# Moving the expert scaling to ScalarE and the causal mask to GpSimd in an eight-core, twelve-layer kernel, with a new load order and new issue tables

## The chip, the cores and the metric

The kernel runs on the 8 cores of one Trainium2 chip. Each core works alone on four of 32 sequences; there is no exchange between cores. The metric is the device time of the slowest core in microseconds, median of the runs taken.

The names of the engines in the profile: PE is TensorE (PEld its weight loads), DVE VectorE, ACT ScalarE, POOL GpSimd, and SP (SyncE) issues the transfers.

## The reference, cut to what matters

A stack of layers is applied to sequences of 256 tokens with 128 features each: attention with rotary embedding, soft-capped scores and a causal mask (layer a); a LoRA mixture (f1); attention without a mask (b); a LoRA mixture (f2); a delta rule (d, s, r); a latent attention with a mixture of experts (g1); a gated recurrence (h); and the g layer once more (g2). Every layer adds to the running value x. Two places matter here, in the kernel's own terms:

```
a:  p[h] = exp(CAP * tanh(score[h] / (sqrt(8) * CAP)))     key by query, 16 heads
    p[h] = p[h] * causal                                   zero where the key is later than the query
    out  = (p[h] . v) / sum of p[h]
g:  gate = softmax(xm . Wg)                                per token over 8 experts
    x    = x + sum over e of gate[e] * (xm . We[e])        8 experts, each 128 by 128
```

## The kernel before

A core takes its four sequences as four "lanes" (0 to 3). A lane has two PSUM banks and its own buffers. Each layer is written once per lane and engine as a generator, and every `yield` cuts it into steps. The function `run` (L1456) lets the lanes advance one step at a time in the order that the string `ORDER[engine]` (L93 to L116) gives: a digit is a lane, and its next step on this engine is issued. So the instruction order of each engine is fixed by its table, over all four lanes, and an instruction whose semaphore isn't there yet holds up everything behind it on that engine, whatever the lane. The number behind a `yield` is the step's place in its layer; the tables were made from such numbers and from costs, outside this file.

The places that the change touches:

- **Loads at the start** (`_(sp)`, L1465 to L1480). SP issues in this order: tokens of lane 0, first constants, tokens of lane 1, first weights, the rotation tables (`TURN_CONSTS`, 1184 columns or 592 KB, L1473), tokens of lanes 2 and 3 (L1474), the other constants, columns, rows and weights. Lane by lane, PE turns the tokens (L532), DVE copies them (L537), PE and ACT take the norm (L344 to L361), and DVE writes the normed tokens (L382). The rotation tables are first read by DVE at L591.
- **Causal mask** (a_layer, L628 to L636). Of 16 heads, ACT takes the Tanh one by one (L502) and the Exp four by four (L509). For each four ("quad"), DVE multiplies the masked part of the four heads, 128 by 1024 elements, with a triangle of ones (L636). `pe_attend` waits for the quad's mask (L464) before it multiplies the quad with the values (L486). ACT reuses a ring of 8 heads (L499), so head 8 waits for the first quad to be through PE.
- **GpSimd** has little to do: it clears buffers at the start, splits the keys into parts in the layers a and b (`pool_split_k`, L407 and L410), and sums pairs of heads in layer b (L822).
- **Experts** (g_layer, L1183 to L1208 on PE, L1226 to L1237 on ACT, L1316 to L1329 on DVE). A tile of 128 tokens takes two rounds of four experts, so a lane has 4 rounds per g layer, and there are 32 rounds on a core (4 lanes, 2 layers). In a round PE multiplies (L1191) into the lane's second bank, and DVE scales the four experts by their gates, 128 by 512 elements in one instruction (L1323). The next round's product waits for that, since it goes to the same bank. `GATED_ON_DVE` is (0, 1, 2, 3): DVE takes all four rounds, and the ACT branch issues nothing. After the second round of a tile DVE adds its two halves (L1329), so PE turns and sums only four blocks per tile (L1206; before them, in g2, it adds x itself, L1201). A "turn" is a matrix product with the identity, issued by the program as one instruction and seen in the trace as two.

In g2 the turned sum goes through ACT (L1431) to the output store.

Of the kernel before, what the change touches and what calls it, by code (L numbers as in the profile page):

```python
# [26 lines left out]
P = 128  # L27
# [20 lines left out]
GATED_ON_DVE = (0, 1, 2, 3)  # L48
# [38 lines left out]
def once(names):  # L87
# [6 lines left out]
    pe=("01010123200100123113022132230303003121001201200000102012010200000231111100120012220020223101100111103212"  # L94
        "31223121111222231111320101220123332222223100233210323010101221002103333313233123323333333232320300000000"
        "00000100111331101110110310310311031010320000203202130221020221002012202102120201010111111020011120121210"
        "21032311323030323123232332321332023321110232022013231320032210322131302003332231030213132133233131232133"
        "33321211211323322230000303002222233000003000301030110301003010301010301111330133031011212221012101211101"
        "22021212212212102320123123232221212032123323212332133123332023300301233032033230321301330131100013322033"
        "02130102330013312111200012101213321323232201123210203322100333022223300013101323113223111232332031100002"  # L100
        "0232033211031303103101310332211221200323112332132123223232333333"),
    act=("01011020100102301201313221322320200333010013012012010012012020120021010120032121213112312312312123230011"
        "23012211002230031312302020102211333303032331212333332023300003030300100101100101013011311120021212102100"
        "22020212222113020323013200321100303011330202003313211322313122131131112112232302203233222322321333132033"
        "33033300303002031111131112202222220100002333311333131102000232200020100110000013313231012203102011111121"
        "22222222221131330123222333333333330010033303211111322222303313323"),
    dve=("01230100010110010100210011311220232011222333322223333303210021012331201012102110002001000301111101122220"
        "00222221101200003120101013111212323220000000000000010010031023101323113231323132121313111111113332232222"
        "22322222232232323232300033033030303030303033030333333310110001011110111112021201102002002020100202020200"
        "20122000111230111312302211131111111111310330302333230212300203000222222200220233122202220010233311001111"  # L110
        "33310302331113013133333313233023331121223222112222211223120020013302200033020320332332113113310131131030"
        "10103020232020022220031032023302113101131011110000031132331132323212233222123302001212110123022333332330"
        "33022033232201131312123220000121301000133323320200213113301311013101001302013220203220032102121201213031"
        "313113331313231321222222122322323332333333333"),
    pool=("0210011223330011220000100130301111222112223322333333"),
    sp=("00001111222233330000111102222133233300001010111212222233333310021233"))  # L116
# [42 lines left out]
    pool_pairs=[("b_summed", HEADS // 2)],  # L159
    dve_heads=[("a_masked", QUADS), ("b_row_max", HEADS)],  # L160
    pe_experts=[("g1_experts", 2 * TT), ("g2_experts", 2 * TT)],
    act_gated=[("g1_gated", 2 * TT - len(GATED_ON_DVE)), ("g2_gated", 2 * TT - len(GATED_ON_DVE))],
    dve_joined=[("g1_joined", TT), ("g2_joined", TT)],
    dve_gated=[("g1_scaled", len(GATED_ON_DVE)), ("g2_scaled", len(GATED_ON_DVE))],
# [11 lines left out]
def build(nc, x_in, weights, columns, rows, consts, out):  # L176
# [11 lines left out]
    with ctx:  # L188
# [60 lines left out]
        def lane_of(lane):  # L249
# [189 lines left out]
            def pe_attend(pe, at, L, causal):  # L439
                for m in range(QUADS + 1):  # L440
# [98 lines left out]
            def a_layer(e, eng):  # L539
# [46 lines left out]
                if eng == "dve":  # L586
# [41 lines left out]
                    tri = K("causal")[:, 0:P].unsqueeze(1).unsqueeze(1).broadcast_to([P, 4, TT, P])  # L628
                    for quad in range(QUADS):
                        yield 25 + 4 * quad + 4  # L630
                        if quad == 0:
                            e.wait_ge(consts_in, 32)
# [8 lines left out]
                if eng == "pool":  # L641

                    yield 0
                    e.memset(QX.rearrange("p h t -> p (h t)").bitcast(F32), 0.0).then_inc(sem("a_q_cleared"), 1)
                    yield from pool_split_k(e, 14, L, 32)
                if eng == "sp":
                    yield from sp_spread(e, 18, L, KV_A)
# [456 lines left out]
            def g_layer(e, eng, L, ready):  # L1104
# [104 lines left out]
                if eng == "act":  # L1209
# [16 lines left out]
                    for r in range(2 * TT):  # L1226
                        if r in GATED_ON_DVE:
                            continue
# [408 lines left out]
```

## Time and profile before

| what | us |
|---|---|
| median of 3 runs (591.2 to 593.6) | 592.6 |
| the profiled execution | 593.3 |
| its span on the slowest core, core 2 (first to last instruction) | 591.5 |
| spans of the 8 cores | 582.3 to 591.5 |
| PE busy of that span | 488.5 |
| DVE busy | 406.6 |
| ACT busy | 290.2 |
| POOL busy | 68.3 |

The profiled execution is one of the kind that the runs measure; 1.8 us of its time lie outside the span. Busy times are of the slowest core, and all times below count from its first instruction. The stages of the four lanes overlap: lane 0 is in the g1 layer while lane 3 is still in s.

### The profile page before, as it was taken

How to read it: one execution, taken by the hardware profiler on the slowest of the kernel's cores; microseconds unless marked ns; L12 is line 12 of the kernel's file. 1: busy time of each engine (PE TensorE's matmuls, PEld its weight loads, DVE VectorE, ACT ScalarE, POOL GpSimd, SP SyncE). 2: the span in 40 equal slices, each digit the busy share in tenths (PEclk: the TensorE clock that was granted, in tenths of full speed). 3: DMA queues.
4: the chain of work that ended last, by engine and by line, in shares of the span. 5: the costliest groups of instructions: out<-in, count | busy, mean ns of one | idle time of the engine just before them, and what ended most of it. 6: DMA issues, size and time to landing. Idle time of an engine off the chain costs nothing.

```text
span 591.5 us, 15260 instructions; the slowest of 8 cores (582.3 to 591.5 us)
## 1 busy us (share of the span) xinstructions
PE 488.5 (83%) x6648; PEld 327.4 (55%) x6648; DVE 406.6 (69%) x925; ACT 290.2 (49%) x566; POOL 68.3 (12%) x60
## 2 busy tenths in 40 slices
PE   5857779957797989777678798899998997998985
PEld 2423445633443445455457566676766675886663
DVE  4783345879673835775527437599979599999974
ACT  2569999841566586641231031112367796642020
POOL 8130000110156443100000000000000000000000
PEclk9967989996799999995956587899998999899999
DMA  8554000081405001202101100000000000000001
GB/s 186 185 136 99 2 1 2 21 172 31 101 2 110 2 4 21 37 6 41 22 4 23 21 3 3 2 3 1 1 0 0 2 1 1 0 1 2 0 1 35
DMA packets 34015, 18.98 MB, mean 32 GB/s; under 512 B 19164, under 2 KB 32668, under 8 KB 33244
## 3 DMA queue, kind: packets, MB, share of 16 engines
q1 hardware_dynamic: 33948, 18.00, 13.8%
q8 instruction: 52, 0.85, 0.6%
q14 instruction: 15, 0.12, 0.1%
HBM read 11.18 MB, written 6.72 MB: 30 GB/s over the span
## 4 chain that ended last, share of the span: by engine, by line
PE 35%; DVE 25%; ACT 18%; DMA 13%; issue 6%; SPq 2%; POOL 1%; DVEq 0%; ACTq 0%; POOLq 0%
PE ps L1161 6%; PE ps L906 5%; DVE bands L1124 4%; DMA bands<-q_out 4%; PE ps L486 3%; ACT arena L502 3%; ACT arena L509 2%; PE ps L1191 2%; ACT L242 2%; DVE bands L1294 2%; PE ps L1171 2%; DMA gram_out<-arena 2%; PE ps L347 2%; PE ps L456 2%; DVE bands L1114 2%
## 5 line engine op out<-in xcount | busy, mean ns | idle before, releaser
L1161 PE MATMUL ps<-bands,const_sb 128*128 128x256 f32 x256 | 68.4, 421 | 4.2 <-DVE bands L1114 4.2
L456 PE MATMUL ps<-bands 128*128 128x256 bf16 (+1 forms) x256 | 45.9, 280 | 22.5 <-ACT arena L502 11.3
L1161 PEld LDWEIGHTS ps<-bands,const_sb 128*128 128x128 f32 x256 | 53.0, 211 | 15.5 <-DVE bands L1114 5.6
L511 ACT ACTIVATE arena<-ps,eps 128x512 f32<-128x512 f32 x64 | 42.0, 683 | 27.0 <-PE ps L456 26.8
L800 DVE TENSOR_REDUCE arena<-ps 128x2 f32<-128x512 f32 x64 | 41.4, 685 | 13.8 <-PE ps L753 13.2
L906 PE MATMUL ps<-arena,bands 32*32 32x16 f32 (+1 forms) x1984 | 36.3, 207 | 17.0 <-issue 10.0
L906 PEld LDWEIGHTS ps<-arena,bands 32*32 32x32 f32 x1984 | 29.2, 131 | 33.8 <-issue 24.8
L822 POOL TENSOR_TENSOR arena<-arena 128x512 f32<-128x512 f32 x32 | 40.4, 1282 | 54.0 <-PE ps L486 41.7
L456 PEld LDWEIGHTS ps<-bands 128*128 128x128 bf16 x256 | 18.7, 102 | 48.7 <-ACT arena L502 20.1
L1191 PE MATMUL ps<-w_sb,arena 128*128 128x512 f32 x64 | 34.7, 625 | 4.9 <-DVE bands L1323 3.2
L636 DVE TENSOR_TENSOR arena<-arena,const_sb 128x1024 f32<-128x1024 f32 x16 | 19.3, 1223 | 26.6 <-ACT arena L509 26.6
L984 DVE COPY arena<-ps 128x32 f32<-128x32 f32 x60 | 11.0, 186 | 37.6 <-PE ps L906 37.4
L1124 DVE TENSOR_TENSOR bands<-VX,ps 128x2048 f32<-128x2048 f32 x16 | 36.5, 2281 | 0.2
L486 PE MATMUL ps<-arena,VX 128*32 128x256 f32 (+1 forms) x512 | 35.1, 377 | 1.7 <-DVE arena L636 1.5
L1114 DVE TENSOR_TENSOR bands<-arena,ps 128x2048 f32<-128x2048 f32 x16 | 35.8, 2282 | 0.6 <-PE ps L1153 0.4
L1171 PEld LDWEIGHTS ps<-const_sb,bands 128*128 128x128 f32 x256 | 31.6, 192 | 4.3 <-issue 1.9
L347 PE MATMUL ps<-arena,const_sb 128*128 128x256 f32 x88 | 31.9, 452 | 2.5 <-ACT arena L367 1.6
L1171 PE MATMUL ps<-const_sb,bands 128*128 128x128 f32 x256 | 32.9, 277 | 1.0 <-DVE bands L1294 1.0
L753 PE MATMUL ps<-bands 128*128 128x256 bf16 x128 | 26.4, 306 | 7.9 <-DVE arena L800 4.0
L502 ACT ACTIVATE arena<-ps 128x384 f32<-128x384 f32 x64 | 28.0, 513 | 3.8 <-PE ps L456 3.5
L906 PE MATMUL ps<-bands 32*32 32x32 f32 (+1 forms) x1504 | 25.5, 223 | 4.1 <-issue 3.8
L1323 DVE TENSOR_TENSOR bands<-ps,small 128x512 f32<-128x512 f32 x32 | 22.0, 686 | 8.5 <-PE ps L1191 8.4
(268 smaller groups left out, 968.2 us busy)
## 6 DMA issues: line engine op xcount, KB each, us to landing
bands<-q_out SPq DMA_DIRECT2D x8, 384.0 KB, 5.5
w_sb<-weights_dram SPq DMA_DIRECT2D x1, 2284.0 KB, 16.1
q_out<-arena SPq DMA_DIRECT2D x8, 192.0 KB, 2.2
bands<-k_out SPq DMA_DIRECT2D x4, 384.0 KB, 5.8
q_out<-arena SPq DMA_DIRECT2D x8, 128.0 KB, 2.2
const_sb<-consts_dram SPq DMA_DIRECT2D x1, 768.0 KB, 9.7
k_out<-arena SPq DMA_DIRECT2D x4, 192.0 KB, 2.3
const_sb<-consts_dram SPq DMA_DIRECT2D x1, 592.0 KB, 8.6
```

Of the source, the lines that this page charges most:

```text
L347: pe.matmul(half(3), K("mean"), sq, start=True, stop=True).then_inc(sem(ph + "variance"), 1)
L456: ins = pe.matmul(ps[:, BANK, t * SEQ:(t + 1) * SEQ - lo], KX[:, hk, t * P:(t + 1) * P], QX[:, h, lo:SEQ], start=True, stop=True)
L486: ins = pe.matmul(ps[STRIP * g:STRIP * (g + 1), BANK + 1, (where - 2) * SEQ + lo:(where - 1) * SEQ], lhs, rhs, start=(i == 0 and t == 0 an ...
L502: act.activation(PR[:, n % RING, 0:width], scores, ACT.Tanh, scale=scale / CAP).then_inc(sem(L + "capped"), 1)
L511: act.activation(PR[:, n % RING, 0:width], scores, ACT.Exp, scale=scale, bias=ZERO)\
L800: e.tensor_reduce(neg_max[:, :, n], ps[:, BANK + n % 2, :].rearrange("p (t k) -> p t k", t=TT), AX_X, ALU.max, negate=True).then_inc(sem(" ...
L906: ins = pe.matmul(out[two], lhs[two], rhs[two], skip_group_check=True, **flags)
L1114: return eng_.tensor_tensor(products[t].rearrange("p (d h g) -> p d h g", h=HEADS, g=HEADS), q_tok[:, t].rearrange("p h d -> p d h").unsqu ...
L1124: return eng_.tensor_tensor(products[t].rearrange("p (g h d) -> p g h d", g=HEADS, h=HEADS), scores[:, t].rearrange("p h g -> p g h").unsq ...
L1161: ins = e.matmul(half(t), K("ident"), products[t][:, d * SEQ:(d + 1) * SEQ], start=(k == 0 and d == 0), stop=(d == HD - 1), skip_group_che ...
L1171: ins = e.matmul(half(1)[:, t * P:(t + 1) * P], products[t][:, n * P:(n + 1) * P], K("ident"), start=(t == 0 and n == 0), stop=(n == sums ...
L1191: e.matmul(ps[:, BANK + 1, :], xn[:, t * P:(t + 1) * P], W("g_e", quad * 4 * P, (quad + 1) * 4 * P), start=True, stop=True)\
```

## The change

The scaling of the experts goes from DVE to ACT, in four instructions of 128 by 128 elements per round in place of one of 128 by 512, each with the token's gate as its scale. The addition of two halves goes away, and PE turns and sums all eight blocks of a tile: four of them right behind each round's successor. The causal mask goes from DVE, in quads, to GpSimd, in pairs of heads (128 by 512 elements, 8 per lane); PE waits for two pairs where it waited for a quad. The tokens of lanes 2 and 3 are loaded ahead of the rotation tables. All five tables are new. The digits of each fit the new steps of its engine: 8 more per lane on POOL and on ACT, 4 more on PE, 16 fewer on DVE, as many on SP.

```
-GATED_ON_DVE = (0, 1, 2, 3)
...
-    dve=("01230100010110010100210011311220232011222333322223333303210021012331201012102110002001000301111101122220"
...
-    pool=("0210011223330011220000100130301111222112223322333333"),
-    sp=("00001111222233330000111102222133233300001010111212222233333310021233"))
...
+    dve=("01201300011120100000101002121222110122312222333332333333333010101300201010210100111101012200202111022220200"
...
+    pool=("210300112200311002321010002112112222333300331331220000001100331121122112222233333333"),
+    sp=("00001121221233330000111120222132333300000011111122222233333321120033"))
...
                     i = m - 1
-                    if causal:
-                        pe.wait_ge(*after(L + "masked", m))
-                    else:
-                        pe.wait_ge(*after(L + "summed", 2 * m))
+                    pe.wait_ge(*after(L + ("masked" if causal else "summed"), 2 * m))
...
@@ a_layer, dve
-                    for quad in range(QUADS):
-                        yield 25 + 4 * quad + 4
...
-                        e.wait_ge(*after("a_exp", 4 * (quad + 1) // EXP_HEADS))
-                        n = 4 * quad % RING
-                        v = PR[:, n:n + 4, :].rearrange("p j (t k) -> p j t k", t=TT)[:, :, :, 0:P]
-                        e.tensor_tensor(v, v, tri, ALU.mult).then_inc(sem("a_masked"), 1)
@@ a_layer, pool
                     yield from pool_split_k(e, 14, L, 32)
+                    for pair in range(HEADS // 2):
+                        yield 25 + 2 * pair + 2
+                        e.wait_ge(*after("a_exp", (2 * pair + 1) // EXP_HEADS + 1))
...
+                        n = 2 * pair % RING
+                        v = PR[:, n:n + 2, :].rearrange("p j (t k) -> p j t k", t=TT)[:, :, :, 0:P]
+                        e.tensor_tensor(v, v, tri, ALU.mult).then_inc(sem("a_masked"), 1)
@@ g_layer, pe
                             else:
-                                wait_gated(r - 1)
+                                e.wait_ge(*after(L + "gated", r))
                             e.matmul(ps[:, BANK + 1, :], xn[:, t * P:(t + 1) * P], W("g_e", quad * 4 * P, (quad + 1) * 4 * P), start=True, stop=True)\
                                 .then_inc(sem(L + "experts"), 1)
-                        if r and r % 2 == 0:
-                            yield 41.3 + 1.5 * r
-                            t = r // 2 - 1
-                            e.wait_ge(*after(L + "joined", t + 1))
+                        if r:
+                            yield 40 + 1.5 * r
+                            if r == 2 * TT:
+                                e.wait_ge(*after(L + "gated"))
+                            t = (r - 1) // 2
...
                             for n in range(4):
-                                block, other = gated[:, 2 * t, n, :], K("ident")
+                                block, other = gated[:, r - 1, n, :], K("ident")
@@ g_layer, act
                     for r in range(2 * TT):
-                        if r in GATED_ON_DVE:
-                            continue
                         yield 41 + 1.5 * r
...
                         e.wait_ge(*after(L + "experts", r + 1))
                         for n in range(4):
@@ g_layer, dve
-                    for r in range(2 * TT):
...
-                            e.tensor_tensor(gated[:, r, :, :], ps[:, BANK + 1, :].rearrange("p (e f) -> p e f", e=4),
-                                            small[:, 3, 4 * r:4 * r + 4].unsqueeze(2).broadcast_to([P, 4, P]), ALU.mult).then_inc(sem(L + "scaled"), 1)
-                        if r % 2:
...
-                            e.tensor_tensor(gated[:, r - 1, :, :], gated[:, r - 1, :, :], gated[:, r, :, :], ALU.add).then_inc(sem(L + "joined"), 1)
@@ _(sp)
             sp.dma_start(w_sb[:, 0:first_n], weights[:, 0:first_n]).then_inc(first_weights_in, 16)
-            sp.dma_start(const_sb[:, first_k:turn_k], consts[:, first_k:turn_k]).then_inc(turn_consts_in, 16)
             for _, load_tokens, _, _ in lanes[2:]:
                 load_tokens(sp)
+            sp.dma_start(const_sb[:, first_k:turn_k], consts[:, first_k:turn_k]).then_inc(turn_consts_in, 16)
```

## Rows read from the trace of the kernel before

**Rows 1.** Busy time by stage: us, then PE, PEld, DVE, ACT, POOL, PEclk, DMA, GB/s

```profile
47.00:120.00 73.00, 60.56 (x684) 35.45 (x684) 41.11 (x105) 68.63 (x120) 3.25 (x4) 0.94 0.09 23
...
380.00:440.00 60.00, 56.33 (x510) 44.16 (x499) 51.67 (x94) 17.45 (x35) 0.00 (x0) 1.00 0.00 1
440.00:497.00 57.00, 51.37 (x242) 36.76 (x240) 46.70 (x90) 44.84 (x85) 0.00 (x0) 0.97 0.00 1
...
540.00:568.00 28.00, 24.00 (x135) 18.79 (x135) 27.83 (x38) 4.21 (x9) 0.00 (x0) 1.00 0.00 1
568.00:592.00 24.00, 17.05 (x94) 11.62 (x93) 12.43 (x30) 3.60 (x10) 0.00 (x0) 0.99 0.08 23
```

**Rows 2.** Groups by line: what, count | busy us, mean ns | idle before, releasers

```profile
L822 POOL TENSOR_TENSOR arena<-arena 128x512 f32<-128x512 f32 x32 | 40.4, 1282 | 54.0 <-PE ps L486 41.7 <-ACT arena L511 12.3
...
L1323 DVE TENSOR_TENSOR bands<-ps,small 128x512 f32<-128x512 f32 x32 | 22.0, 686 | 8.5 <-PE ps L1191 8.4
...
L636 DVE TENSOR_TENSOR arena<-arena,const_sb 128x1024 f32<-128x1024 f32 x16 | 19.3, 1223 | 26.6 <-ACT arena L509 26.6
...
L486 PEld LDWEIGHTS ps<-arena,VX 128*32 128x32 f32 x512 | 12.7, 112 | 14.6 <-issue 7.8 <-DVE arena L636 2.2 <-POOL arena L822 1.2
...
L1329 DVE TENSOR_TENSOR bands<-bands 128x512 f32<-128x512 f32 x16 | 11.0, 684 | 0.7
```

**Rows 3.** Busy time of line L1323 alone by stage: us, DVE, PEclk, DMA, GB/s

```profile
380.00:440.00 60.00, 5.49 (x8) 1.00 0.00 1
440.00:497.00 57.00, 5.46 (x8) 0.97 0.00 1
...
540.00:568.00 28.00, 3.46 (x6) 1.00 0.00 1
```

**Rows 4.** Groups by line, ScalarE instructions that bound the new one

```profile
L1370 ACT ACTIVATE bands<-bands,col_sb 96x256 f32<-96x256 f32 x8 | 4.4, 593 | 0.4
...
L1225 ACT ACTIVATE small<-small,eps 128x16 f32<-128x16 f32 x8 | 2.4, 305 | 22.1 <-DVE small L1310 22.1
```

**Rows 5.** Chain of work that ended last: start us, us, what (x instructions)

```profile
430.78 1.10 ACT bands L1370 x2
...
581.91 0.70 DVE bands L1323
...
582.65 1.12 PE ps L1191 x2
...
586.59 0.70 DVE bands L1329
...
587.82 0.91 PE ps L1206 x8
```

**Rows 6.** Timeline of the start: start us, us, engine, line, instruction, idle before

```profile
2.71 0.43 SPq L1473 DMA_DIRECT2D const_sb<-consts_dram  x1
...
11.19 0.91 ACT L361 ACTIVATE arena<-arena,eps 128x256 f32<-128x256 f32 x2
...
11.70 1.11 PE L532 MATMUL ps<-const_sb,x 128*128 128x128 f32 x4 [1.05 <-DMA x<-x_dram_in]
...
12.43 0.85 DVE L537 COPY x<-ps 128x256 f32<-128x256 f32 x2 [5.28 <-PE ps L532]
...
13.19 0.75 DVE L382 TENSOR_TENSOR arena<-ps,arena 128x256 f32<-128x256 f32 x2
...
16.41 0.41 DVE L591 TENSOR_TENSOR arena<-ps,const_sb 32x256 f32<-32x256 f32 x1 [2.48 <-ACT arena L572]
...
37.40 1.98 DVE L393 CAST arena<-arena 128x256 bf16<-128x256 f32 x1
37.40 2.49 POOL L410 TENSOR_TENSOR arena<-arena 32x256 bf16<-32x256 f32 x1 [1.43 <-ACT arena L402]
```

**Rows 7.** Transfers by issue: what, queue, count, KB each, us to landing

```profile
const_sb<-consts_dram SPq DMA_DIRECT2D x1, 592.0 KB, 8.6
```

**Rows 8.** Line L393 alone on DVE: duration in ns, min/median/max

```profile
L393 DVE CAST arena<-arena x8: 275/290/1984, 26.0 to 179.9; 128x256 bf16<-128x256 f32 x8
```

More of the change, by code:

```diff
@@ L93 @@
 ORDER = dict(
[L94 to L106, printed above, removed]
@@ L107 @@
-    dve=("01230100010110010100210011311220232011222333322223333303210021012331201012102110002001000301111101122220"
[L108 to L114, printed above, removed]
@@ L1127, in value_products @@
                         v_tok[:, t].rearrange("p d g -> p g d").unsqueeze(2).broadcast_to([P, HEADS, HEADS, HD]), ALU.mult)
-                def wait_gated(r):
-                    on_dve = sum(i <= r for i in GATED_ON_DVE)
-                    if r in GATED_ON_DVE:
-                        e.wait_ge(*after(L + "scaled", on_dve))
-                    else:
-                        e.wait_ge(*after(L + "gated", r + 1 - on_dve))
                 if eng == "pe":
@@ L1189, in g_layer @@
                             else:
[L1190 removed]
+                                e.wait_ge(*after(L + "gated", r))
                             e.matmul(ps[:, BANK + 1, :], xn[:, t * P:(t + 1) * P], W("g_e", quad * 4 * P, (quad + 1) * 4 * P), start=True, stop=True)\
                                 .then_inc(sem(L + "experts"), 1)
[L1193 to L1196 removed]
+                        if r:
[3 more added lines that the diff above has]
+                            t = (r - 1) // 2
                             token_tile = half(0)[:, t * P:(t + 1) * P]
[L1198 to L1199 removed]
+                            if L == "g2_" and r % 2 == 1:
+                                if r == 1:
                                     e.wait_ge(*after("g2_sum"))
[L1201 removed]
+                                e.matmul(token_tile, x[:, t * P:(t + 1) * P], K("ident"), start=(r == 1), stop=False, skip_group_check=True)
                             for n in range(4):
[L1203 removed]
+                                block, other = gated[:, r - 1, n, :], K("ident")
                                 if L == "g2_":
                                     block, other = other, block
[L1206 to L1207 removed]
+                                ins = e.matmul(token_tile, block, other, start=(L == "g1_" and r == 1 and n == 0),
+                                               stop=(r % 2 == 0 and n == 3), skip_group_check=True)
                     ins.then_inc(sem(L + "mixed"), 1)
@@ L1226, in g_layer @@
                     for r in range(2 * TT):
-                        if r in GATED_ON_DVE:
-                            continue
                         yield 41 + 1.5 * r
-                        if r == min(set(range(2 * TT)) - set(GATED_ON_DVE)):
+                        if r == 0:
                             e.wait_ge(*after(L + "gate"))
@@ L1315, in g_layer @@
                     e.tensor_tensor(tile(3), tile(2), by_token(stat[:, 2, :]), ALU.mult).then_inc(sem(L + "gate"), 1)
-                    for r in range(2 * TT):
-                        k = sum(i < r for i in GATED_ON_DVE)
-                        if r in GATED_ON_DVE:
-                            yield 41 + 1.5 * r
-                            if k == 0:
-                                e.wait_ge(*after(L + "gate"))
-                            e.wait_ge(*after(L + "experts", r + 1))
-                            e.tensor_tensor(gated[:, r, :, :], ps[:, BANK + 1, :].rearrange("p (e f) -> p e f", e=4),
-                                            small[:, 3, 4 * r:4 * r + 4].unsqueeze(2).broadcast_to([P, 4, P]), ALU.mult).then_inc(sem(L + "scaled"), 1)
-                        if r % 2:
-                            yield 41.9 + 1.5 * r
-                            wait_gated(r - 1)
-                            wait_gated(r)
-                            e.tensor_tensor(gated[:, r - 1, :, :], gated[:, r - 1, :, :], gated[:, r, :, :], ALU.add).then_inc(sem(L + "joined"), 1)
                     if L == "g2_":
```

39 lines of the change are left out of this document (26 added, 13 removed).

## The prediction, made before the change was run

> **What bounds the kernel now.** I read the busy times by stage first, since one average over twelve layers hides that the bound changes [rows 1]. The reader is to see four things there. From 47 to 120 us, the attention of layer a, ACT works 68.63 of 73 us: it is the bound, and DVE with 41.11 us has room. From 380 to 440 us, where the lanes pass through g1, PE works 56.33 of 60. From 440 to 497 us, g1 of the late lanes beside h of the early ones, PE works 51.37 of 57, and ACT has 44.84 us of work already. From 540 to 568 us, in g2, DVE works 27.83 of 28 us, and PE only 24.00. After that the machine empties: from 568 us on neither is full, and what is left is the chain of the last lane.
>
> Second come the groups by line, for the prices [rows 2], and the share of the scaling in each stage [rows 3]. Third is the chain of waits, for what the last lane does when nothing else runs [rows 5]. Fourth is the timeline of the start [rows 6]. The sum goes against the profiled execution, 593.3 us (span 591.5 and 1.8 around it); the median of the runs is 0.7 lower.
>
> **The price of a scaling on ACT.** DVE needs 0.686 us for a round [rows 2]. The trace of before has no ACT instruction of 128 by 128 with a scale per partition. The nearest are smaller, 128 by 16 at 0.305 us, and larger, 96 by 256 with scale and bias per partition at 0.593 [rows 4]. 128 columns lie 47% of the way from 16 to 256, which makes 0.44 us. Two of the larger ones in a row take 1.10 us [rows 5], so a successor adds 0.08 less than its own time, and a round of four is 0.44 + 3 x 0.36 = 1.52 us. Ends: 0.305 + 3 x 0.225 = 0.98 and 0.593 + 3 x 0.51 = 2.1. I take 1.5, since both nearest rows fit one line. In all, ACT gets 32 x 1.52 = 49 us, and DVE loses 22.0 + 11.0 us of scaling and joining [rows 2].
>
> **The price of turning eight blocks.** Four blocks, eight instructions in the trace, take 0.91 us [rows 5]. There is one more such group for every two rounds: 16 groups, 14.6 us of PE.
>
> **Stage by stage.**
>
> - Start. DVE takes the copies of lanes 2 and 3 ahead of the norm of lane 0: it stands idle for 5.28 us until PE has turned these tokens, which land at 11.70, and the norm runs only at 13.19 [rows 6]. Its input comes from ACT, which begins L361 at 11.19 and takes two of them in 0.91, so the first is there at about 11.65. With tokens ahead of the 592 KB of tables and a DVE table that begins 0,1,2,0,1,3 (only lane 2's copy stands before the norms of lanes 0 and 1), the norm can start 1.5 us earlier. The tables were issued at 2.71 and took 8.6 us to land, at 11.3 [rows 6, 7]; behind 256 KB more that is hardly a microsecond after 11.70, and their first reader starts at 16.41. So moving them costs nothing, with 4 us of cover; without it the whole front would wait for them. I take -1.5, from -2 (ACT's table also brings lane 0's second half of the norm forward) to 0, where lane 2's later load is late all the same.
> - Mask. The 19.3 us that DVE loses [rows 2] are worth nothing between 47 and 120 us, because ACT is the bound there [rows 1]. A pair on GpSimd costs about 1.28 us, by the sum of pairs in layer b, which has the same shape; a quad thus waits 2.56 where it took 1.22, so 1.3 more. PE's weight loads stood waiting for a mask for 2.2 us in all [rows 2], so mostly ACT, with other lanes' work, hides it. The last quad of the last lane has no such cover: +1.3. The lower end is 0; five quads exposed would be +6.6. On POOL, masks wait for an Exp, and behind them stand the key splits: in its new table lane 3's second split comes after seven masks, the last of them lane 2's first. SP's store of lane 3's keys waits for that split. ACT is full with the other lanes then, so I cost it at nothing; once ACT runs dry there, a mask or two in front of it cost 1.3 each.
> - The shared port. DVE's cast L393 took 1.98 us where its median is 0.290, while GpSimd's subtraction, begun in the same moment, took 2.49 [rows 6, 8]: the two engines can block each other. The new masks bring 32 chances for that. The Trainium skill ("SBUF — State Buffer", "Who interferes with whom") says that a DVE instruction with two SBUF inputs or in a 2-port mode and a GpSimd instruction that reads SBUF hold a shared port exclusively, so that the later one waits for the whole of the other; the cast's row agrees in kind. By the rows I add nothing to the sum: DVE has 32 us to spare in that stage, and over 50 once the masks are gone [rows 1, 2]. The end where wide instructions do meet on the last lane is a rival below.
> - 380 to 440 us. 8 rounds fall here [rows 3], so 4 more groups on PE: 56.33 + 3.6 = 59.9 of 60 us. DVE falls to 43, which helps only where PE waited for it. +1.5, from 0 to +3.6.
> - 440 to 497 us. 8 rounds again: ACT gets 8 x 1.52 = 12.2 and stands at 57.0 of 57 us, PE at 55.0. A stage with one in-order queue this full doesn't keep its length, as each scaling waits for its product with h steps of other lanes queued behind it, and PE and DVE wait for those. Rounds can slip to where ACT has room. +4, from 0 to +12.2.
> - 540 to 568 us. 6 rounds and 2 joins go from DVE: 3.46 + 2 x 0.684 = 4.8 of 27.83 us. PE gets 3 groups, 24.00 + 2.7 = 26.7 of 28, so it takes over as the bound. At the 94% that it reached from 380 to 440, 26.7 us of work fill the stage just as now. -1.5, from -4.8 to 0.
> - The last lane. From scaling to scaling it now takes 0.70 + 1.12 + about 0.09 of issue = 1.91 us [rows 5]; with ACT 1.52 + 1.12 + 0.09 = 2.73. From the first scaling to the end of the fourth: 3 x 1.91 + 0.70 = 6.43 now, 3 x 2.73 + 1.52 = 9.71 then. From the join's start at 586.59 to L1206 at 587.82 another 1.2 us go away: the join itself and x's own turn behind it, which now stands a round earlier. Net 9.71 - 6.43 - 1.2 = +2.1; with the ends of the price -0.1 to +4.4.
>
> The sum: -1.5 + 1.3 + 0 + 1.5 + 4 - 1.5 + 2.1 = +5.9, so 599.2 against the profiled execution and 598.5 against the median: 1.0% slower. All ends together give 585.7 to 619. The new tables reorder steps everywhere, which no row prices; they are one reason for the even case below.
>
> **Rivals.**
>
> - Faster: the end of the kernel is set by DVE alone. For it: 27.83 of 28 us from 540 to 568. Against: PE is close behind and gets more work. It decides if PE fills over 97% of its time there; then 4.8 go there and 1.5 at the start, the tail costs nothing at the lower end of ACT's price, and the other stages stay: 592.6 - 6.4 = 586.2. Chance 0.19.
> - Much slower: ACT is the new bound from 440 to 497 us. For it: 57.0 of 57 us by the sum above. Against: 17.45 of 60 us in the stage before, to which rounds may move. It decides if a scaling stands behind the h steps of another lane more often than not; the stage then grows by the whole 12.2 in place of 4: 606.7. Chance 0.14.
> - GpSimd and DVE lock each other out in layer a. By the pair of 37.40 us, a wide DVE instruction loses up to 1.7 us [rows 6, 8]. If two wide ones of each lane's next layer meet a mask, that is 3.4 us on the last lane: 601.9. Chance 0.05. The Trainium skill's page named above leads to this case.
> - Even: the costs are covered by the slack that a fresh table finds, or don't arise since the transfers of lanes 2 and 3 land no earlier and rounds move to free places. PE has 17% of its span idle in the mean (488.5 of 591.5 busy). 592.6 within 3. Chance 0.20.
>
> **How the numbers follow.** The forecast's case, 595.6 to 604, has 0.42. With a measurement that can tell about 0.5%, faster is below 589.6: 0.19. Within is 0.20. Slower is 0.42 + 0.14 + 0.05 = 0.61. The range leaves out the last of either end: 587 to 611, where the low end holds most of the faster case and the high end most of the ACT case, but not all its bounds at once.
>
> **What would show it.** The norm of lane 0 on DVE at about 11.7 us. 32 masks of about 1.28 us on POOL, and ACT over 90% busy from 47 to 120 us as before. 128 scalings of 0.44 us on ACT, ACT at 90% or more where h and g1 overlap. PE near 98% from 380 to 440 us, and over 94% in g2, with DVE well below 90%. A round of the last lane of 2.7 us. The prediction is wrong if ACT scales a round in 1.0 us, if PE fills g2 beyond 97%, or if the stages between 120 and 380 us, in which nothing but the order changes, move by more than 3 us: then the tables decide and not the parts.

## The result, and the profile after

The changed kernel takes 605.43 us (median of 4 runs, 602.89 to 606.86) where the kernel before, run beside it, takes 591.9. The ratio is 1.022 [1.0176, 1.0265]: 13.5 us slower by the medians, 13.0 by the ratio. Times here and below are medians of all runs, while ratios, and the us worked out from them, are those of the runs in the faster of the program's two states, so the two can differ by about 2 us. The profiled execution took 602.89 us; its span is 601.1 us, on core 5.

The busy times by stage of the changed kernel, cut as in [rows 1], with the other stages too; the columns are us, PE, PEld, DVE, ACT, POOL, PEclk, DMA, GB/s:

```profile
0.00:47.00 47.00, 30.20 (x102) 16.49 (x102) 27.45 (x90) 25.14 (x54) 18.47 (x18) 0.77 0.68 170
47.00:120.00 73.00, 60.95 (x642) 33.90 (x642) 17.77 (x75) 65.60 (x113) 38.45 (x33) 0.89 0.08 20
120.00:240.00 120.00, 98.32 (x864) 48.62 (x864) 79.35 (x196) 63.64 (x122) 43.34 (x38) 0.89 0.27 54
240.00:380.00 140.00, 112.76 (x3588) 80.55 (x3588) 79.85 (x241) 42.52 (x97) 5.03 (x5) 0.72 0.10 17
380.00:440.00 60.00, 57.63 (x775) 46.91 (x775) 43.27 (x81) 25.61 (x63) 0.00 (x0) 1.00 0.01 2
440.00:497.00 57.00, 54.73 (x284) 41.88 (x282) 40.38 (x76) 51.41 (x109) 0.00 (x0) 1.00 0.00 1
...
540.00:568.00 28.00, 26.33 (x157) 21.45 (x155) 22.74 (x35) 13.11 (x33) 0.00 (x0) 1.00 0.00 1
```

The same view of the kernel before, for the stages that [rows 1] leave out:

```profile
0.00:47.00 47.00, 29.57 (x102) 16.27 (x102) 29.22 (x85) 25.70 (x55) 20.83 (x19) 0.88 0.66 170
...
120.00:240.00 120.00, 100.47 (x898) 51.03 (x902) 80.28 (x218) 66.75 (x135) 41.75 (x36) 0.91 0.26 52
240.00:380.00 140.00, 110.18 (x3816) 82.01 (x3812) 76.55 (x217) 36.98 (x84) 2.49 (x2) 0.73 0.10 17
```

Read ACT first, the bound from 47 to 120 us. The first 240 us hold no expert, so its work in them should be the same. Before it did 25.70 + 68.63 + 66.75 = 161.1 us of work by then [rows 1], after 25.14 + 65.60 + 63.64 = 154.4. The missing 6.7 us are not yet done: 3.5 of them are the Exp of layer b, of whose 64 instructions 57 have run by 240 us where it was 63, and most of the rest is norms. Of ACT's work, 5.5 us more turn up from 240 to 380. The late stages look as forecast: PE at 96% from 380 to 440 and 94% in g2, DVE down from 27.83 to 22.74 us there, ACT at 90% from 440 to 497. The early one does not quite: ACT falls from 94% to just under 90% between 47 and 120 us, where over 90% was forecast.

The groups by line that answer to [rows 2] (what, count | busy us, mean ns | idle before, releaser):

```profile
L1220 ACT ACTIVATE bands<-ps,eps,small 128x128 f32<-128x128 f32 x128 | 48.0, 457 | 19.7 <-PE ps L1177 11.9
...
L815 POOL TENSOR_TENSOR arena<-arena 128x512 f32<-128x512 f32 x32 | 40.3, 1280 | 69.0 <-PE ps L479 51.9
L638 POOL TENSOR_TENSOR arena<-arena,const_sb 128x512 f32<-128x512 f32 x32 | 40.0, 1273 | 42.0 <-ACT arena L502 41.9
```

A scaling on ACT took 0.457 us and a mask on GpSimd 1.273, against 0.44 and 1.28 in the working. The end of the chain of waits, to be laid beside [rows 5] (start us, us, what):

```profile
590.19 1.52 ACT bands L1220 x4
591.71 0.04 issue
591.75 1.14 PE ps L1177 x2
...
592.91 1.51 ACT bands L1220 x4
...
597.19 1.17 PE ps L1193 x8
```

A round of the last lane takes 592.91 - 590.19 = 2.72 us, forecast 2.73. The start, beside [rows 6], as the timeline shows it (start us, us, engine, line):

```profile
10.73 0.50 ACT L357 ACTIVATE arena<-arena,eps 128x256 f32<-128x256 f32 x1
...
11.27 0.42 DVE L378 TENSOR_TENSOR arena<-ps,arena 128x256 f32<-128x256 f32 x1
```

Lane 0's norm runs on DVE at 11.27 in place of 13.19 us. So nearly every part does locally what it should, and the kernel is 13.5 us slower.

**Where the time is lost, by lane.** The view of one line gives, behind the durations, the first and the last start over the four lanes. The line that adds the delta rule to x runs just before a lane enters g1. Here it is for the slowest core of each run: before, after, and then two experiments that are told below, h_early and f_mask:

```profile
L1102 DVE TENSOR_TENSOR x<-x,arena x4: 424/424/426, 307.0 to 412.8; 128x256 f32<-128x256 f32 x4
```

```profile
L1095 DVE TENSOR_TENSOR x<-x,arena x4: 424/424/427, 310.3 to 425.1; 128x256 f32<-128x256 f32 x4
```

```profile
L1100 DVE TENSOR_TENSOR x<-x,arena x4: 424/425/426, 305.7 to 414.4; 128x256 f32<-128x256 f32 x4
```

```profile
L1099 DVE TENSOR_TENSOR x<-x,arena x4: 424/426/426, 315.8 to 420.9; 128x256 f32<-128x256 f32 x4
```

The last lane reaches the first expert layer at 425.1 us where it was 412.8: 12.3 us late. No scaling on ACT, of any lane, starts before 413.2 us. For the steps between I gave each instruction its lane by its place in the engine's issue order, and took the mean over the 8 cores. Lane 3, ends of the steps, in us later than in the kernel before:

| kernel | first scores | a done | b done | at g1 (r done) | h done | g2 gates | output |
|---|---|---|---|---|---|---|---|
| (before, at us) | 58.2 | 123.3 | 249.8 | 407.9 | 520.8 | 574.0 | 583.3 |
| after | +16.4 | +18.0 | +31.0 | +15.1 | +14.9 | +10.6 | +13.1 |
| u_mask | +16.7 | +18.9 | +32.3 | +14.6 | +14.2 | +9.9 | +12.5 |
| u_key | +18.1 | +19.3 | +32.4 | +15.5 | +15.2 | +10.9 | +13.5 |
| u_scale | +16.7 | +18.6 | +31.1 | +16.2 | +21.7 | +25.1 | +27.0 |
| u_all | +16.0 | +18.6 | +32.1 | +18.8 | +24.7 | +28.3 | +30.2 |
| x_turn4 | +17.5 | +18.1 | +31.5 | +13.8 | +12.5 | +8.0 | +10.6 |
| x_act1 | +17.3 | +19.0 | +32.3 | +14.8 | +14.8 | +9.2 | +9.4 |
| f_mask | +0.3 | +9.3 | +8.6 | +8.8 | +8.8 | +9.0 | +9.0 |
| f_turn8 | 0.0 | +0.2 | -0.5 | +0.4 | +3.4 | +6.7 | +5.9 |
| f_act | +0.1 | +0.2 | -0.3 | +1.4 | +14.5 | +18.2 | +22.4 |
| f_both | +0.6 | +0.4 | -0.3 | +2.5 | +16.8 | +22.9 | +25.2 |
| f_tok | -1.6 | -1.5 | -1.3 | -0.6 | -0.8 | -0.8 | -0.8 |
| h_early | +0.3 | +0.1 | -0.4 | +3.5 | +2.7 | -1.7 | +0.9 |

In the changed kernel lane 3 is 15.1 us late at g1 and 13.1 at the end: through all of the experts it loses nothing more. Lanes 1 and 2 reach g1 18.6 and 17.7 us late as well, lane 0 only 4.3. That is the reading the experiments had to test.

### The profile page after: what moved, and what is told of

Same layout as the page of the kernel before. It is cut to its first block, busy times and chain, and to the rows that moved or that the text cites. A ratio compares the mean times of both kernels' runs of the same rounds, so it can differ in the third digit from the quotient of the medians.

```text
span 601.1 us, 15593 instructions; the slowest of 8 cores (595.3 to 601.1 us)
## 1 busy us (share of the span) xinstructions
PE 508.4 (85%) x6776; PEld 342.2 (57%) x6776; DVE 357.2 (59%) x861; ACT 334.9 (56%) x694; POOL 105.3 (18%) x92
## 3 DMA queue, kind: packets, MB, share of 16 engines
q1 hardware_dynamic: 33948, 18.00, 13.8%
## 4 chain that ended last, share of the span: by engine, by line
PE 52%; DVE 18%; ACT 14%; DMA 7%; issue 5%; SPq 2%; POOL 1%; DVEq 0%; ACTq 0%
PE ps L1147 7%; PE ps L899 6%; PE ps L479 5%; PE ps L1177 4%; DVE bands L1107 3%; PE ps L1157 3%; PE ps L1193 3%; DMA bands<-q_out 3%; PE ps L343 3%; PE ps L452 3%; ACT arena L495 2%; PE ps L340 2%; PE ps L1325 2%; DVE bands L1117 2%; ACT arena L502 2%
## 5 line engine op out<-in xcount | busy, mean ns | idle before, releaser
L1147 PE MATMUL ps<-bands,const_sb 128*128 128x256 f32 x256 | 63.2, 399 | 3.3 <-DVE bands L1107 2.9
L452 PE MATMUL ps<-bands 128*128 128x256 bf16 (+1 forms) x256 | 47.2, 283 | 18.7 <-ACT arena L495 8.8
L1220 ACT ACTIVATE bands<-ps,eps,small 128x128 f32<-128x128 f32 x128 | 48.0, 457 | 19.7 <-PE ps L1177 11.9
L1147 PEld LDWEIGHTS ps<-bands,const_sb 128*128 128x128 f32 x256 | 50.0, 200 | 13.2 <-DVE bands L1107 5.2
L638 POOL TENSOR_TENSOR arena<-arena,const_sb 128x512 f32<-128x512 f32 x32 | 40.0, 1273 | 42.0 <-ACT arena L502 41.9
L899 PE MATMUL ps<-arena,bands 32*32 32x16 f32 (+1 forms) x1984 | 32.6, 201 | 13.7 <-issue 8.5
L899 PEld LDWEIGHTS ps<-arena,bands 32*32 32x32 f32 x1984 | 26.3, 120 | 27.1 <-issue 18.9
L479 PE MATMUL ps<-arena,VX 128*32 128x256 f32 (+1 forms) x512 | 36.4, 397 | 3.2 <-POOL arena L638 3.2
L899 PE MATMUL ps<-bands 32*32 32x32 f32 (+1 forms) x1504 | 27.0, 229 | 8.1 <-issue 6.3
L378 DVE TENSOR_TENSOR arena<-ps,arena 128x256 f32<-128x256 f32 x20 | 8.4, 421 | 37.4 <-ACT arena L357 37.4
## 6 DMA issues: line engine op xcount, KB each, us to landing
w_sb<-weights_dram SPq DMA_DIRECT2D x1, 2284.0 KB, 16.4
```

What stands on the lines that cost most here:

```text
L452: ins = pe.matmul(ps[:, BANK, t * SEQ:(t + 1) * SEQ - lo], KX[:, hk, t * P:(t + 1) * P], QX[:, h, lo:SEQ], start=True, stop=True)
L479: ins = pe.matmul(ps[STRIP * g:STRIP * (g + 1), BANK + 1, (where - 2) * SEQ + lo:(where - 1) * SEQ], lhs, rhs, start=(i == 0 and t == 0 an ...
L899: ins = pe.matmul(out[two], lhs[two], rhs[two], skip_group_check=True, **flags)
L1147: ins = e.matmul(half(t), K("ident"), products[t][:, d * SEQ:(d + 1) * SEQ], start=(k == 0 and d == 0), stop=(d == HD - 1), skip_group_che ...
L1220: ins = e.activation(gated[:, r, n, :], ps[:, BANK + 1, n * P:(n + 1) * P], ACT.Identity, bias=ZERO, scale=small[:, 3, expert:expert + 1])
```

## The experiments

Kernels f_* are the kernel before with one part of the change, its steps put into the old tables where the replaced steps began. Kernels u_* are the changed kernel with a part undone within its own tables. Kernels x_* make one suspected cost smaller by leaving work out. The last, h_early, joins the two orders.

**f_turn8**: PE turns eight blocks, DVE still scales.

```
-                        if r and r % 2 == 0:
+                        if r:
...
-                                block, other = gated[:, 2 * t, n, :], K("ident")
+                                block, other = gated[:, r - 1, n, :], K("ident")
...
-                            e.tensor_tensor(gated[:, r - 1, :, :], gated[:, r - 1, :, :], gated[:, r, :, :], ALU.add).then_inc(sem(L + "joined"), 1)
```

> The kernel before with one part alone: PE turns and sums all eight blocks of a tile, and DVE's join of the halves goes; DVE still scales, and the tables are those of before with the new steps behind the products that they follow. Theory turning (16 groups of 0.91 us are 14.6 us of work on PE, which is the bound from 380 us on): +6 to +10 us, 598 to 602, PE busy about 503 us. Rival relief (DVE loses 11.0 us of joins, and it was the bound in g2): 588 to 593. Rival tables (the parts cost little, the new order does): within 2 us of before.

Measured: 598.28 against 590.92 us, ratio 1.0108 [1.0064, 1.0152], so 6.4 us, as the turning theory had it. Lane 3 is on time at g1 (+0.4) and falls behind in h and g2 (+3.4, +6.7). In an order made for the join, PE's additional work is not covered.

**f_act**: ACT scales all rounds, DVE still joins.

```
-GATED_ON_DVE = (0, 1, 2, 3)
+GATED_ON_DVE = ()
```

> The kernel before with one part alone: ACT scales all rounds, DVE still joins and PE turns four blocks; ACT's steps stand in its old table where DVE's scalings began in the trace. Theory ACT (a round on ACT takes 1.5 us in place of 0.69, each product waits for it, and ACT gets 49 us where h keeps it busy): +3 to +6 us, 595 to 598. Rival turning (the scaling itself is free, since DVE loses 22 us of work in return): within 2 us of before. Rival tables: within 2 us of before.

Measured: 616.32 against 590.92, ratio 1.0394 [1.0328, 1.0459], so 23.3 us, far above every expectation. Its busy time by stage, columns as above:

```profile
380.00:440.00 60.00, 52.57 (x442) 41.10 (x435) 43.31 (x76) 25.11 (x61) 0.00 (x0) 0.97 0.00 1
440.00:497.00 57.00, 46.36 (x208) 32.70 (x206) 34.18 (x63) 51.16 (x107) 0.00 (x0) 0.94 0.00 1
```

Its waits in g1 and h, 440 to 520 us (who waited for whom: us in total, times, longest us):

```profile
DVE bands L1329 <- ACT bands L1235: 6.7, 4, 2.5
...
DVE bands L1410 <- ACT bands L1370: 3.9, 2, 2.9
PE ps L1191 <- ACT bands L1235: 3.8, 2, 3.3
```

Here PE drops to 46.36 of 57 us and both PE and DVE wait for ACT: the picture that the prediction drew for 440 to 497 us, and its rival of +12.2 with it. But it is the picture of this order, in which ACT's scalings stand where DVE's stood. The same view of the changed kernel has no row with a wait for a scaling.

**f_both**: the two edits above together.

> The kernel before with both parts of the expert change, ACT's scaling and PE's eight blocks, tables of before with the new steps put in. If both prices add: +9 to +14 us, 601 to 606, the most of what the change cost. If turning alone costs: as f_turn8. If the tables cost: within 3 us of before.

Measured: 617.29 against 590.92, ratio 1.0433 [1.0376, 1.049]. The whole expert part, put into the old order by hand, costs 25.6 us, nearly twice what the whole change costs and twice the forecast of +9 to +14.

**f_mask**: the masks on GpSimd in pairs.

```
-                        e.wait_ge(*after("a_exp", 4 * (quad + 1) // EXP_HEADS))
...
-                        e.tensor_tensor(v, v, tri, ALU.mult).then_inc(sem("a_masked"), 1)
...
                     yield from pool_split_k(e, 14, L, 32)
...
+                        e.wait_ge(*after("a_exp", (2 * pair + 1) // EXP_HEADS + 1))
...
+                        e.tensor_tensor(v, v, tri, ALU.mult).then_inc(sem("a_masked"), 1)
```

> The kernel before with one part alone: the causal mask on GpSimd, in pairs; POOL's new steps stand where DVE's masks began in the trace, so that lane 3's key split stays ahead of nearly all of them. Theory key split (the mask costs the change only because lane 3's split of the keys was put behind it): 592 to 595, lane 3's first scores near 60 us as before. Rival mask (pairs on GpSimd hold up PE in themselves): +3 to +7 us, 595 to 599, with PE waiting for L638's like for over 5 us.

Measured: 600.79 against 590.92, ratio 1.0148 [1.0108, 1.0189], so 0.0148 x 590.92 = +8.7 us (6.4 to 11.2 by the interval), more than either expectation. All of it arises in layer a, and nothing is added or given back later (the table above: +9.3 after a, +9.0 at the end). The waits of f_mask from 47 to 130 us, in the same form:

```profile
POOL arena L642 <- ACT arena L506: 42.0, 9, 11.5
PEld ps L483 <- POOL arena L642: 14.6, 9, 4.3
...
PE ps L483 <- POOL arena L642: 12.4, 7, 4.0
...
ACT arena L499 <- PE ps L456: 5.6, 6, 1.8
```

PE stood 12.4 us for masks, which it did for 1.5 us in this stretch before, and ACT stood 5.6 us for the scores that PE issues, where it was 2.4. ACT's busy time from 47 to 120 us, columns as above, falls below the 68.63 us of before:

```profile
47.00:120.00 73.00, 56.89 (x634) 33.47 (x635) 16.09 (x63) 64.12 (x111) 35.32 (x29) 0.91 0.06 15
```

But part of this belongs to the place and not to the mask. Between lane 3's last two masks the old table has a key split of layer b, and both masks ran beside wide instructions of DVE (casts of 1.24 us at 126.46 and at 128.54, with a median of 0.29):

```profile
125.81 1.74 POOL L642 TENSOR_TENSOR arena<-arena,const_sb 128x512 f32<-128x512 f32 x1 [1.63 <-ACT arena L506]
127.51 0.71 POOL L407 TENSOR_TENSOR arena<-arena 128x256 f32<-128x256 f32 x1
128.19 1.45 POOL L642 TENSOR_TENSOR arena<-arena,const_sb 128x512 f32<-128x512 f32 x1
```

So this quad was masked 3.83 us after its first pair began, and PE waited 3.99 us for it. The median mask here took 1.27 us. On the same core, six DVE instructions that ran beside masks took 4.6 us more than the medians of their lines. The changed kernel has the same masks, and its waits in the same stretch are:

```profile
PEld ps L479 <- POOL arena L638: 3.8, 3, 3.2
PE ps L479 <- POOL arena L638: 3.2, 2, 2.9
```

Its tables place the masks so that PE waits for few of them, and still lane 3 is later.

**u_mask, u_key, u_scale, u_all**: within the changed kernel's order, the masks go back to DVE; or lane 3's key split moves ahead of the masks on POOL and ACT; or the expert part of before comes back; or all parts of before do, with the new load order kept. The edits of u_mask and u_scale are those above in reverse; u_key changes two tables alone, ACT's in the same way as POOL's:

```
-    pool=("210300112200311002321010002112112222333300331331220000001100331121122112222233333333"),
+    pool=("210300112233001100221010002112112222333300331331220000001100331121122112222233333333"),
```

> The changed kernel with the mask undone: DVE masks quads again, POOL has no masks; new tables, with DVE's masks where the first pair of a quad began on POOL. Theory experts: 602 to 606, lane 3 earlier in layer a but the end where it was. Rival mask and split: 593 to 598. Rival tables: over 606.

> The changed kernel with three steps of lane 3 moved: the two halves of its key split ahead of the first mask on POOL, and ACT's middle part of that split ahead to match. Theory key split (lane 3's first scores come 14 us late because its split stands behind seven masks, and lane 3 ends last): lane 3's keys stored near 48 us in place of 60, its scores from about 62 us in place of 74.5 where PE's table lets them, and 596 to 601. Rival slack (lane 3's start stands late in the tables of PE and ACT as well, so the split only fills a wait): 603 to 606.

> The changed kernel with the expert part undone: DVE scales and joins, PE turns four blocks; its new tables, with DVE's steps put where ACT's scalings began in its trace. Theory experts (most of the change's +13 us is the expert part, and the new tables have already taken up what a better place can): 593 to 598. Rival mask and split (the loss is in layer a): 602 to 606, no better than the change. Rival tables (a table only suits the parts that it was made for): over 606.

> The new tables and the new load order without the parts: DVE masks, scales and joins, PE turns four blocks. Theory parts (the parts cost, the new order by itself does not): 590 to 596. Rival tables (the new order is itself the worse one): 600 or more.

Measured, against 590.5 us: u_mask 603.33, 1.0211 [1.0176, 1.0246]; u_key 603.98, 1.0213 [1.0171, 1.0254]; u_scale 618.63, 1.0472 [1.0427, 1.0517]; u_all 622.82, 1.0527 [1.0481, 1.0573]. Undoing the mask gains nothing that can be measured, and neither does the key split. In u_key the last part of lane 3's split runs at 48.7 us in place of 59.1 (mean of the cores), and its first scores are still 18.1 us late, so it is the other tables that place them late. Undoing the experts makes it 2.5% worse. In u_all the work is that of the kernel before, to the instruction but for the order, and it is the slowest of all: 32 us above before.

These four and f_act, f_both show a limit of the method. A table holds the order for one set of parts, and a part put into another's table pays for the misfit. Such a pair bounds nothing unless a run without misfit stands beside it. The expert part has one (h_early below); the mask has none, so neither the 8.7 us of f_mask nor the nothing of u_mask is its price.

**x_turn4** and **x_act1** keep the changed kernel's order and make one cost smaller, the turning on PE or the scaling on ACT. x_turn4 leaves out four of a tile's eight experts, and x_act1 three of a round's four gates, so neither computes the layer; they serve for the time alone:

```
-                            for n in range(4):
+                            for n in range(4) if r % 2 == 0 else ():
```

```
-                        for n in range(4):
...
+                        ins = e.activation(gated[:, r, :, :].rearrange("p e f -> p (e f)"), ps[:, BANK + 1, :], ACT.Identity, bias=ZERO,
+                                           scale=small[:, 3, 4 * r:4 * r + 1])
```

> The changed kernel in its own tables, with the turns of the first and third round of every lane left out (each tile sums only four of its eight experts): 16 groups of 0.89 us, 14 us, less work on PE, every wait and every step in its place. Theory turning (PE is full from 380 us on, so what it is given lengthens the kernel): 592 to 597, PE busy about 494 us. Rival ACT (the rounds' length on ACT sets the pace, PE only looks full): 602 to 606.

> The changed kernel in its own tables, with one ACT instruction of 128 by 512 for a round in place of four of 128 by 128 (one gate scales all four experts of a round, three gates are left out): a round takes about 0.75 us in place of 1.55, nearly DVE's 0.69. Theory turning: 600 to 604, only the last lane's rounds get shorter, 2 to 3 us. Rival ACT: 592 to 597.

Measured, against 593.1 us: x_turn4 602.72, 1.0167 [1.0123, 1.0211]; x_act1 601.47, 1.0137 [1.0099, 1.0176]. Taking away about 14 us of PE's turning is worth 0.5% (of 1.022, with intervals that overlap), and half of ACT's scaling 0.8% (the intervals touch). Each run gave the time that was expected if the other cost set the pace, so neither cost alone does. The larger part of the loss stays in both, and lane 3 reaches g1 13.8 and 14.8 us late, as in the changed kernel. The line view of x_act1's scaling shows how much smaller it was:

```profile
L1218 ACT ACTIVATE bands<-ps,eps,small x32: 758/777/778, 415.6 to 595.0; 128x512 f32<-128x512 f32 x32
```

**f_tok**: the kernel before with the new load order alone, its tables untouched.

```
-            sp.dma_start(const_sb[:, first_k:turn_k], consts[:, first_k:turn_k]).then_inc(turn_consts_in, 16)
...
+            sp.dma_start(const_sb[:, first_k:turn_k], consts[:, first_k:turn_k]).then_inc(turn_consts_in, 16)
```

> The kernel before with one part alone: the tokens of lanes 2 and 3 loaded ahead of the rotation tables, all tables those of before. Theory start (DVE stands at the copies of lanes 2 and 3 until 12.4 us, with the norm of lane 0 behind them): these tokens land 1 to 2 us earlier and the kernel gains 0.5 to 1.5 us, 589 to 591. Rival slack (layer a is bound by ACT and takes up any earlier start): within 0.5 us of before.

Measured: 590.2 against 593.1, ratio 0.996 [0.9937, 0.9982]. Its timeline of the start:

```profile
10.10 0.88 DVE L537 COPY x<-ps 128x256 f32<-128x256 f32 x2 [3.38 <-PE ps L532]
10.38 0.91 ACT L361 ACTIVATE arena<-arena,eps 128x256 f32<-128x256 f32 x2
...
11.32 0.76 DVE L382 TENSOR_TENSOR arena<-ps,arena 128x256 f32<-128x256 f32 x2 [0.35 <-ACT arena L361]
...
13.29 0.41 DVE L591 TENSOR_TENSOR arena<-ps,const_sb 32x256 f32<-32x256 f32 x1 [1.22 <-ACT arena L572]
```

DVE's idle time ahead of the copies falls from 5.28 us [rows 6] to 3.38, the norm moves from 13.19 to 11.32, and the first reader of the rotation tables starts at 13.29 where it was 16.41, waiting for ACT and not for the tables. This swap of two lines is the fastest kernel of the study by its ratio.

**h_early**: the decisive run. Every step that the kernel before started before 395 us keeps the old order, on all engines, with the old load order and masks on DVE. That is 595 steps on PE, 349 on ACT and 515 on DVE, and the whole tables of POOL and SP. What is left follows the order of the changed kernel, with its expert part.

```
-GATED_ON_DVE = (0, 1, 2, 3)
+GATED_ON_DVE = ()
...
-                        if r and r % 2 == 0:
+                        if r:
...
```

> The order of before on every engine for the steps that it started before 395 us (up to the routing of the last lanes), with its load order and its masks on VectorE, and after that the order of the changed kernel with its expert part (ScalarE scales every expert, TensorE turns eight blocks a tile). Theory, the loss arises ahead of the expert part, in the new order of layers a to s, and the expert part in its own order costs nothing net: 589 to 596 us, with the last lane's routed tokens near 408 us as before. Rival, the scaling on ScalarE and the turning cost in themselves: 600 to 606 us with the same routed tokens near 408 us. Third, the two orders do not fit where they are joined: over 606 us, and then this run tells nothing of the parts.

Measured: 593.26 (10 runs) against 591.88 (13 runs), ratio 1.003 [1.0006, 1.0053]. That is 1.8 us [0.4, 3.1], where the whole change costs 13.0 by its ratio. The first theory holds, though lane 3 comes to g1 3.5 us late. What h_early takes from the changed kernel is the order up to 395 us together with its masks and its load order. The load order alone gains (f_tok), and undoing the masks alone gains nothing (u_mask, with its misfit); so what is left is the order, or the order as it was made for those masks. Its busy times by stage:

```profile
380.00:440.00 60.00, 58.45 (x509) 46.95 (x508) 45.58 (x89) 30.11 (x71) 0.00 (x0) 1.00 0.00 1
440.00:497.00 57.00, 54.50 (x298) 42.29 (x297) 43.94 (x70) 53.61 (x114) 0.00 (x0) 1.00 0.00 1
...
540.00:568.00 28.00, 26.57 (x155) 21.20 (x154) 21.31 (x33) 12.53 (x33) 0.00 (x0) 1.00 0.00 1
```

From 440 to 497 us ACT has 53.61 of 57 us of work, as in the prediction's jam, yet PE does 54.50 us where it did 51.37 [rows 1]. An order that puts the scalings where ACT is free lets both be full at once. Lane 3, by the table, gains 5.2 us from g1's start to g2's gates (+3.5 to -1.7) and loses 2.6 in its last rounds, which nothing covers.

## Why the prediction was right or wrong

The sign and most single prices were right. The sum gave 598.5 us, +5.9; measured were 605.43, +13.5. The forecast's own case, 595.6 to 604 us, was missed by 1.4 us. That 605.43 still lies inside the whole range is luck: its upper part was there for the ACT jam, which did not come. The working behind it was wrong in the main: the time is lost where the sum had nearly nothing, and not where it had most.

- **The step that failed: "The new tables reorder steps everywhere, which no row prices; they are one reason for the even case".** The sum took them at nothing, and the even case as slack to be found. Ahead of g1 the changed kernel loses 15 us on lane 3, with the mask undone (+14.6), with the key split undone (+15.5) and with all parts undone (+18.8); under the old order up to 395 us, with DVE's masks and the same expert part behind it, the kernel is 1.8 us slower and no more. The prediction named the sign to look for, stages between 120 and 380 us that move by more than 3 us: lane 3 stands 31.0 us late in the middle of them.
- **Mask, +1.3 with 0 to 6.6: the cover fails in the old order, and the size stays open.** Alone, in the old order, it costs 8.7 us, above the upper end, but with the misfit of that place in it. The price was right (1.273 us a pair). "Mostly ACT, with other lanes' work, hides it" took the bound engine as one that is always fed. In f_mask PE waited 12.4 us for masks, ACT waited longer for the scores that PE gives it, and ACT did 64.12 us of work from 47 to 120 us in place of 68.63. In the changed kernel the order is another: PE waits 3.2 us for masks, and undoing them gives nothing.
- **Lane 3's key split behind seven masks, at nothing.** It does come late. But moving it forward alone changes nothing (u_key), since lane 3 is held back elsewhere too. Nothing was the right price for the split, and the wrong one for what it was a sign of: tables that agree to run lane 3 later.
- **Start, -1.5.** Right for the part alone: the norm at 11.27, forecast about 11.7, the tables in time. Alone it gives -2.4 us (f_tok, [-3.7, -1.1]). In the changed kernel lane 0's norm is 1.8 us early, lane 3's 3.1 us late, and nothing of the gain reaches the end.
- **Experts from 380 to 568 us, +1.5, +4 and -1.5, and the last lane, +2.1.** Together +6.1; measured +1.8 (h_early). The last lane is right (2.6 by the table; a round 2.72 us). That leaves about -0.8 us for three stages that were to cost +4.0 together. By the views the +4 is the term that was too large: from 440 to 497 us ACT is as full as forecast, and yet PE does more than before. No run takes that stage by itself. That DVE's freed time and an order made for the scalings are what let PE work is an argument. The turning costs what it should: L1193 has 16.9 + 16.7 us of PE's busy time, L1206 had 8.8 + 8.5, so 16.3 more, forecast 14.6.
- **The shared port, 0.** Right for the changed kernel, by where its tables put the masks: on each core one DVE instruction that ran beside a mask was held up. In f_mask six were, by 4.6 us in all on the core shown. The one of the changed kernel, with the mask beside it, in the timelines of DVE and GpSimd of the changed kernel:

```profile
120.43 1.25 DVE L389 CAST arena<-arena 128x256 bf16<-128x256 f32 x1
...
119.04 2.49 POOL L638 TENSOR_TENSOR arena<-arena,const_sb 128x512 f32<-128x512 f32 x2 [1.31 <-ACT arena L502]
```

The cast has a median of 0.294 us here. This one ended at 121.68, 0.15 us after the two masks, so about 0.95 us went to waiting. The Trainium skill ("SBUF — State Buffer", "Who interferes with whom") has the later of two such instructions wait for the whole of the other; this pair agrees.

- **The rivals.** Faster through DVE: refuted, though DVE is relieved just as it says (21.31 us from 540 to 568 in h_early); PE takes over at 95%. The ACT jam, 606.7 us, comes nearest in the number and is wrong as the cause: ACT reaches 51.41 of 57 us, and lane 3 is no later behind that stage than ahead of it. Even: the costs of the experts are nearly covered, as it says, but the fresh tables lose time where it hoped for slack.

**What stays open.** Which of the layers a to s loses most by the new order, and whether an order exists that takes GpSimd's masks without loss, was not tried. With them lane 3 comes to g1 8.8 us late in the old order and 15.1 in the new one; the new tables may be late because they were made for late masks, or for reasons of their own. Taking the masks out of a fixed order can't tell the two apart. That the fewer us of ACT's work by 240 us are the way in which the order loses is read from the views, not shown by a run. The new load order together with the expert part of h_early was not run either. TensorE's granted clock is also lower where lane 3 falls behind: from 47 to 120 us, as a mean over the cores and over its two levels, half and full speed, 0.90 of full speed in the changed kernel and in f_mask and 0.88 in u_mask, where it is 0.94 before and in h_early. PE is busy for 61 us of that stretch, and 61 x (1 - 0.90 / 0.94) makes about 3 us, an estimate from these numbers, and lane 3's first scores, early in that stretch, are already 16.4 us late. So the clock can be a part of the loss but hardly the most of it, and no run separates it from the order.

## What to carry to other kernels

Where the order of every engine is written down, a table is a part of the change like any other, and here the dearest: the same instructions cost 32 us more in an order made for the other kernel (u_all), and an expert part that costs 25.6 us in an order not made for it costs 1.8 in its own. So before pricing operations, compare the new order with the old for the lane that ends last, on all engines together, and see at which step it first falls behind. And when parts are undone to find a loss, join whole orders at a point in time; a part alone in a foreign order measures the misfit with it.

## What was not expected of the hardware

One ACT instruction of 128 by 512 with a scale per partition took 0.777 us (x_act1), against 1.51 us for the four of 128 by 128 that it replaces. An estimate from these two sizes, 0.457 and 0.777 us: a column costs (777 - 457) / 384 = 0.83 ns, and some 0.35 us of each instruction, seen alone, don't depend on its size. And PE's busy time isn't steady to better than 1%: the kernel before shows 488.5 us on its slowest core and 476.8 on another, and f_tok, with the same instructions in the same order on PE, the following on its slowest:

```profile
sum 590.00, PE 483.70 PEld 325.75 DVE 405.70 ACT 290.67 POOL 66.66; mean PE 53.74 PEld 36.19 DVE 45.08 ACT 32.30 POOL 7.41
```

So differences of 5 us in PE's busy total carry no argument; an engine's idle time in one stage, and the lateness of one lane, do.
